# Layer 2, first pass: place numbers and turned-back weights read from PSUM, one-hots made 24 chunks ahead

### Which function is being tuned?

```python
def _gat_layer(x, src, dst, W, a_src, a_dst, concat):
    for h in range(W.shape[0]):
        Wh = x @ W[h]
        es = Wh @ a_src[h]
        ed = Wh @ a_dst[h]
        e = jax.nn.leaky_relu(es[src] + ed[dst], LRELU_ALPHA)
        att = _seg_softmax(e, dst, n)
        out = jax.ops.segment_sum(att[:, None] * Wh[src], dst, num_segments=n)
        outs.append(out)
    if concat:
        return jax.nn.elu(jnp.concatenate(outs, axis=-1))

def _rel_gcn_layer(x, src, dst, w, W):
    deg = jax.ops.segment_sum(w, dst, num_segments=n)
    norm = w / jnp.maximum(deg[dst], 1e-16)
    h = x @ W
    agg = jax.ops.segment_sum(norm[:, None] * h[src], dst, num_segments=n)
    return jax.nn.relu(agg)
```

### What was edited?

The place numbers 0 to 127, which were read as int16 from SBUF (`columns`), are copied once into a PSUM bank as float32 and read from there. The weights that TensorE turns back lie in PSUM already; `spread` now reads them there rather than from their copy in `G` (the copy is still made, since `sums` adds the weights too). The one-hot is made by a function of its own, 30 slots (24 chunks) before the spread of its chunk, and there are 28 buffers for one-hots rather than 6. Banks are given out anew: two rather than three for the sums, two rather than one for the weights turned back, bank 3 for the turned logits, bank 1 for all node blocks but the last; the waits follow.

```diff
-            R4, R3, RE, RN = 4, 3, 3, 6
+            R4, R3, RE, RN, EARLY = 4, 3, 3, 28, 3 * SLOTS
...
-            total_in = lambda b: banks[:, 4 + b % 3, 0:SUMS]
-            bank_of_block = lambda k: 7 if k % 2 else 1
+            total_in = lambda b: banks[:, 4 + b % 2, 0:SUMS]
+            weights_back = lambda b: banks[:, (2, 7)[b % 2], 0:BC * H]
+            places_in = banks[:, 6, 0:P]
+            logits_in = banks[0:64, 3, P:2 * P]
+            bank_of_block = lambda k: 1 if k < NB - 1 else 5
...
+            one_hot_at = {s - EARLY: c for s, c in chunk_at.items()}
...
                 def places(step):
                     if step == 0:
+                        ready["columns"] = do(e.tensor_copy(places_in, columns[:, 0:P]))
...
-                def spread(c):
+                def place(c):
                     b, j = divmod(c, BC)
                     if c == 0:
                         e.wait_ge(own, ready["places"])
                     if c >= RN:
                         e.wait_ge(e2_mm, c - RN + 1)
-                    e.tensor_scalar(OHN[c % RN], columns[:, 0:P], PLACE[:, b, j:j + 1], None, ALU.is_equal)
+                    e.tensor_scalar(OHN[c % RN], places_in, PLACE[:, b, j:j + 1], None, ALU.is_equal)
+
+                def spread(c):
+                    b, j = divmod(c, BC)
                     e.wait_ge(e2_a, b + 1)
                     row = G[:, c % RING, :]
                     rows = row[:, 0:D].rearrange("p (h k) -> p h k", h=H)
-                    e.tensor_tensor(rows, rows, row[:, D:D + H].unsqueeze(2).broadcast_to([P, H, K]), ALU.mult).then_inc(e2_spread, 1)
+                    a8 = weights_back(b)[:, j * H:(j + 1) * H]
+                    e.tensor_tensor(rows, rows, a8.unsqueeze(2).broadcast_to([P, H, K]), ALU.mult).then_inc(e2_spread, 1)
...
+                for step in range(3):
+                    places(step)
                 for p in range(PERIODS):
                     for q in range(SLOTS):
                         c = chunk_at.get(SLOTS * p + q)
                         if c is not None:
                             spread(c)
+                        c = one_hot_at.get(SLOTS * p + q)
+                        if c is not None:
+                            place(c)
...
-                        if p == 0 and q in (3, 4, 5):
-                            places(q - 3)
...
-                    e.transpose(banks[0:64, 2, 0:P], Z[b % 2], ident).then_inc(e2_zt, 1)
+                    if b >= 2:
+                        e.wait_ge(e2_m2, b - 1)
+                    e.transpose(logits_in, Z[b % 2], ident).then_inc(e2_zt, 1)
...
                 def turn_back(b):
                     e.wait_ge(e2_exp, b + 1)
-                    if b:
-                        e.wait_ge(e2_a, b)
-                    e.transpose(banks[:, 3, P:P + 64], DF[b % 2], ident[0:64, 0:64]).then_inc(e2_back, 1)
+                    if b >= 2:
+                        e.wait_ge(e2_a, b - 1)
+                        e.wait_ge(e2_spread, BC * (b - 1))
+                    e.transpose(weights_back(b), DF[b % 2], ident[0:64, 0:64]).then_inc(e2_back, 1)
...
-                    if j == 0 and b >= 3:
-                        e.wait_ge(r2_evicted, b - 2)
+                    if j == 0 and b >= 2:
+                        e.wait_ge(r2_evicted, b - 1)
...
-                    if k >= 2:
-                        e.wait_ge(r2_scores, k - 1)
+                    if 0 < k < NB - 1:
+                        e.wait_ge(r2_scores, k)
```

More of the change, by code:

```diff
@@ L1927, in logits_turned @@
                         e.wait_ge(e2_less, b - R3 + 1)
-                    e.activation(ZT[b % R3], banks[0:64, 2, 0:P], ACT.Copy).then_inc(e2_ztc, 1)
+                    e.activation(ZT[b % R3], logits_in, ACT.Copy).then_inc(e2_ztc, 1)
                 def expo(b):
@@ L1939, in turned_back @@
                     e.activation(G[:, s:s + BC, ROW:SUMS], WT[:, c0:c0 + BC].unsqueeze(2), ACT.Copy)
-                    e.activation(G[:, s:s + BC, D:D + H], banks[:, 3, P:P + 64].rearrange("p (c h) -> p c h", h=H), ACT.Copy).then_inc(e2_a, 1)
+                    e.activation(G[:, s:s + BC, D:D + H], weights_back(b).rearrange("p (c h) -> p c h", h=H), ACT.Copy).then_inc(e2_a, 1)
                 def weighed(c):
```

### Where does the old version spend its time?

How to read it: one execution, slowest core, us unless ns; L and a number is a source line. 1 busy time by engine, 2 the same in 40 slices (tenths; PEclk the granted TensorE clock), 3 DMA queues, 4 the chain that set the end, 5 groups by cost and what they waited for, 6 DMA issues and landing times.

```text
span 2433.6 us, 46917 instructions
## 1 busy us (share of the span) xinstructions
PE 2072.3 (85%) x11098; PEld 1634.7 (67%) x11098; DVE 1416.9 (58%) x5839; ACT 1301.2 (53%) x5135; POOL 1207.3 (50%) x1244
## 2 busy tenths in 40 slices
PE   3788887887377778777799999999899999999998
PEld 2465555565244445444368887888799999999997
DVE  5677787888266666666446666676534444334443
ACT  3677777776344444444236665676654444444443
POOL 3777777760577777776377777777130000000000
PEclk9997787879578787888899889799899999999999
DMA  3233333346545555554344444444630100000002
GB/s 95 61 90 77 102 104 102 103 123 165 152 114 134 133 130 132 129 134 128 89 107 106 114 116 108 118 117 109 263 141 27 30 27 27 12 17 26 27 27 66
DMA packets 195186, 236.37 MB, mean 97 GB/s; under 512 B 65600, under 2 KB 155198, under 8 KB 194782
## 3 DMA queue, kind: packets, MB, share of 16 engines
q0 software_dynamic: 50176, 131.74, 20.6%
q1 hardware_dynamic: 137924, 98.14, 13.7%
q10 hardware_dynamic: 6810, 3.40, 0.5%
HBM read 186.94 MB, written 46.19 MB: 96 GB/s over the span
## 4 chain that ended last, share of the span: by engine, by line
PE 57%; POOL 14%; issue 12%; DMA 7%; DVE 6%; ACT 2%; ACTq 1%; SPq 0%; DVEq 0%; POOLq 0%
POOL arena L234 14%; PE banks L3159 11%; PE banks L3155 11%; PE banks L1861 6%; PE banks L2221 5%; PE banks L3161 4%; PE banks L2277 4%; DMA arena<-h_table,arena 4%; PE banks L2765 2%; PE banks L2278 2%; PE banks L921 2%; PE banks L2280 1%; PE banks L886 1%; DMA arena<-gat_table,arena 1%; PE banks L889 1%
## 5 line engine op out<-in xcount | busy, mean ns | idle before, releaser
L234 POOL DMA_INDIRECT arena<-value_table,arena x392 | 401.9, 1025 | 211.0 <-DMA ed_table<-arena 91.8
L3155 PE MATMUL banks<-counts,u_parts 128*128 128x448 f32 x1323 | 488.7, 369 | 3.1 <-DVE u_parts L3292 3.1
L3159 PE MATMUL banks<-counts_even,u_parts 128*128 128x448 f32 x1323 | 486.0, 367 | 0.0
L234 POOL DMA_INDIRECT arena<-gat_table,arena x392 | 396.5, 1011 | 159.5 <-issue 89.7
L234 POOL DMA_INDIRECT arena<-h_table,arena x392 | 379.2, 967 | 119.5 <-issue 95.7
L3343 DVE CAST counts_even<-counts 128x448 fp32r<-128x448 bf16 x450 | 163.0, 391 | 317.5 <-PE banks L3159 292.7
L1861 PE MATMUL banks<-arena 128*128 128x265 f32 x784 | 303.5, 518 | 7.1 <-DVE arena L1750 3.6
L3155 PEld LDWEIGHTS banks<-counts,u_parts 128*128 128x128 f32 x1323 | 249.1, 188 | 24.4 <-ACT arena L2782 3.3
L3159 PEld LDWEIGHTS banks<-counts_even,u_parts 128*128 128x128 f32 x1323 | 249.1, 188 | 21.6 <-DVE counts_even L3343 0.3
L889 PEld LDWEIGHTS banks<-arena 128*128 128x128 f32 x784 | 174.6, 254 | 125.8 <-issue 116.8
L3265 ACT ACTIVATE counts_even<-counts 128x896 fp32r<-128x896 bf16 x123 | 117.3, 954 | 207.3 <-PE banks L3159 193.2
(11 more groups left out here) (325 smaller groups left out, 4344.5 us busy)
## 6 DMA issues: line engine op xcount, KB each, us to landing
arena<-ed_table SPq DMA_DIRECT2D x784, 0.5 KB
arena<-turned_rows SPq DMA_DIRECT2D x27, 448.0 KB, 3.4
adj_rows<-arena SPq DMA_DIRECT2D x5, 2400.0 KB
counts<-adj_rows SPq DMA_DIRECT2D x1, 7200.0 KB
sums_rows<-arena SPq DMA_DIRECT2D x49, 132.5 KB
adj_rows<-arena SPq DMA_DIRECT2D x4, 1600.0 KB, 8.9
arena<-h_table,arena POOLq DMA_INDIRECT x392
arena<-value_table,arena POOLq DMA_INDIRECT x392
```

Source lines behind the costliest of these rows:

```text
L234: return e.indirect_dma_start(into, None, table, bass.IndirectOffsetOnAxis(ap=index.bitcast(U32), axis=0))
L3155: e.matmul(banks[:, 2 * r, 0:HALFW], weight, C_odd[:, w0:w0 + HALFW], start=start, stop=stop)
L3159: x = e.matmul(banks[:, 2 * r + 1, 0:HALFW], weight, tile(n), start=start, stop=stop)
```

### How long did it take before?

| | |
|---|---|
| time, median of 3 | 2433.84 us (2432.21 to 2455.16) |
| the profiled execution | 2435.36 us, span 2433.6 us |
| PE busy over the span | 2072.3 us (85%) |
| DVE busy | 1416.9 us (58%) |
| ACT busy | 1301.2 us (53%) |
| POOL busy | 1207.3 us (50%) |
| the pass that changes | its gathers' first instructions lie near 628 us, its last spread is at 1172.5 us |

### What happened to the run time?

Run time went down by 1.0%.

The changed kernel takes 0.9895 of the time of the kernel before (95% interval 0.9868 to 0.9921): about 1% faster, 25.6 us of 2433.84 (2433.84 x 0.0105). Medians of all runs are 2421.06 us against 2445.72 us; most runs of the kernel before lie above the 2433.84 us that the prediction started from, so the ratio is the number to read. One execution of 5775.69 us at a granted clock of 0.335, of the kernel with the one-hot put back into SBUF, is slow and left out of the ratios.

The account below looks back on a forecast made before the run. GpSimd's gathers were taken to bound layer 2's first pass; four fifths of 31 us of stretch would go: 2433.8 - 25 = 2409 us, range 2400 to 2426, with run-out 1 us at most and new waits nothing.

Parts of the forecast that it names:

- What bounds the pass: Layer 2's first pass, about 628 to 1173 us: GpSimd bounds it, idle 0.30 us between gathers, its issue, never longer.
- What stretches the gathers: Same pass: a VectorE operation on SBUF only near a gather's start holds it up; one with a PSUM operand does not.
- Four fifths of 31 us: Over 392 gathers, undisturbed ones save about 31 us; other SBUF-only lines stay, so 25 us was expected to go.
- The run-out and the early one-hots: After the last gather: one-hots made 24 chunks ahead take out 0.28 us a chunk, 1 us at most.
- The new waits: Two banks of sums, freed banks of weights: the waits look for work a period old and cost nothing.
- The rival, slower by PSUM reads or by a ring that fills: PSUM reads slow VectorE and TensorE, or delayed logits let the 40-row ring stop gathers: 2465 us at 0.1 us/chunk; slower 0.06.

### Why was the prediction right?

It named 2409 us, that is a ratio of 0.990 to the 2433.84 us it started from; the measured ratio is 0.9895 (0.9868 to 0.9921). The times themselves were higher on both sides, 2421.06 us against 2445.72 us in the median.

**The main cause.** The change makes the kernel 1% faster because GpSimd, which paces this pass, is no longer held up in its gathers by VectorE's one-hots and products once these have one operand in PSUM. The 392 gathers of the pass sum to 401.9 us before and 376.7 us after, and the pass from first to last gather is shorter by the same 25.2 us. With both operands put back into SBUF, and all else of the change kept, the gathers summed to 407.8 us and the kernel took 0.9992 of the time of before (0.9959 to 1.0025).

**What bounds the pass: right.** The prediction took GpSimd for what bounds the pass. GpSimd's idle time between gathers was 0.30 to 0.32 us before each, and no longer, in both kernels. VectorE's busy time between the first and the last gather rose from 312.0 to 335.8 us, yet the stretch became 25 us shorter. It still waits 119.9 us before the line that needs gathered rows. The lines of the waits of the changed kernel from 600 to 1150 us (who waited for what, total us, times, longest us):

```profile
DVE arena L1712 <- issue: 119.9, 46, 5.5
...
POOL arena L234 <- issue: 84.7, 278, 0.3
```

L1712 is the first line that needs the rows of a batch; "issue" says that the profile names no releaser there, so that these waits end with the landing of gathers is read from the program. The wait of GpSimd is its bare issue, 0.30 us each.

**What stretches the gathers: right for the two lines, too simple as a rule.** The prediction said that a VectorE operation on SBUF alone near a gather's start holds it up, and one with a PSUM operand does not. Before the change 61 of the 103 gathers that met the one-hot or the product 0.115 us after their start were held (they took over 0.975 us; undisturbed ones take 0.945), after it one of 113. But other lines of the changed kernel do not obey. L1737 and L1739, which form the maxima, take two tensors from SBUF and one number per partition from PSUM, and held 15 of the 25 gathers that met them alone. L1714, with all operands in SBUF, held none of 15. So a single number per partition in PSUM is not enough to free the gathers, and not every operation on SBUF alone holds one; what sets L1714 apart is open.

The size of a hold is not that of one operation either. With both operands in SBUF one gather took 3.13 us: VectorE ran operations on SBUF alone back to back for 2.2 us after the gather's sensitive moment, and the gather waited for all of them. But 116 of the 144 held gathers of that kernel got in earlier: they ended 0.80 to 0.86 us after the end of one operation, while the next one on SBUF alone was already running. With the product alone put back the gathers' excess over 0.945 us each rose by 9.6 us, with the one-hot alone by 4.5 us, with both by 31.1 us, most of it in 30 gathers of over 1.3 us. With one of the two lines on PSUM no gather was held across a whole operation of that line, but with the product put back 7 were held across two small copies that read PSUM (L1788 and L1789). So why the two operands don't add up is in part open.

The Trainium skill, page "SBUF — State Buffer", section "SBUF: two separate sides", says that VectorE and GpSimd share one pair of SBUF ports, which one of them holds as a lock for a whole instruction. By it VectorE takes the pair in its 2-port modes, in which GpSimd can't write the descriptors of its DMAs, or with two SBUF inputs, though then only against a GpSimd operation that reads SBUF. The trace agrees in time: the gather of 3.13 us ended 0.82 us after the end of an operation of VectorE, and one of 1.41 us in the kernel before 0.83 us after. L1714, which has two SBUF inputs and held none of 15 gathers, does not fit, and the measurement decides. That the resource is that port is not seen in any run here; what is seen is that the place of the two lines' operands decides.

**Four fifths of 31 us: right, in part by luck.** The prediction expected four fifths of the gathers' excess to go, as other lines on SBUF alone stay; it had not counted them. 25.2 of the 31.5 us went. At the two lines the excess fell by 22.2 us, from 22.7 to 0.5, which alone would be seven tenths. At the other lines, which the change left as they were, it fell by 2.6 us, within the 3 us to which a sum repeats. Of the 6.3 us left, 5.6 us are gathers that met other lines, such as those of the scans and the maxima.

**The run-out and the early one-hots: not settled, and small.** The prediction gave at most 1 us to the one-hots made 24 chunks ahead, which were to shorten the run-out after the last gather. From the last gather of the pass to the first of the next it was 40.1 us before and 37.8 us after; but over kernels with early one-hots it spread from 37.8 to 41.5 us, and with late ones it was 41.7 us. With the one-hots made late and both operands in PSUM the kernel took 0.9868 of the time of before (0.9829 to 0.9907), no worse than the whole change. The 2.3 us are within the spread.

**The new waits: no cost that shows.** The prediction put the waits for the banks given out anew at nothing. With both operands back in SBUF, and these waits kept, the kernel took 0.9992 of the time of before.

**The rival, slower by PSUM reads or by a ring that fills: fell.** The prediction held a slower kernel possible if PSUM reads slowed VectorE and TensorE, or if the ring of 40 gathered rows filled. The one-hot did become slower, from 300 to 338 ns on average, while the product went from 280 to 272 ns; VectorE had the time. TensorE's busy time between the first and the last gather went from 371.9 to 358.2 us. GpSimd never waited longer than 0.32 us for a place in the ring. The rival's time was added up wrongly: 0.1 us for each of 392 chunks is 39 us, so 2473 us from 2433.8, or 2448 us with the gain of 25 us, and not 2465.

### What carries over to other kernels?

Where indirect gathers issued by GpSimd pace a stage, compare their mean with their median (1025 against 949 ns here): if the mean stands well above, and no gather is long that finds VectorE idle, look at where VectorE's operands lie. One tensor operand in PSUM, in a bank that is free or where TensorE has put the data already, freed the gathers here even where VectorE's operation got slower; a single number per partition in PSUM did not. One of two lines that run in turn can be most of it: against both in SBUF the excess fell by 26.6 us with the product alone on PSUM, by 21.5 us with the one-hot alone, and by 31.1 us with both.

### What did the runs show of the hardware that was not expected?

- The holds are not additive: 9.6 and 4.5 us for one operand each, 31.1 us for both. With both in SBUF gathers waited out several operations of VectorE in a row, and one took 3.13 us.
- A held gather mostly ended some 0.82 us after an operation of VectorE: with both operands in SBUF, 133 of 144 ended 0.80 to 0.86 us after the end of one.
- The type of the numbers made little difference: both operands in SBUF gave 402.8 us of gathers with float32 place numbers and 407.8 us with int16, 386.3 us with float32 in PSUM.
- The one-hot from SBUF holds up gathers although only one of its operands is a full tensor (the other is one number per partition): with the product in PSUM and the one-hot in SBUF, 9 of the 52 gathers that met the one-hot alone were held, and none of the 27 that met the product alone. The maxima, with two tensors in SBUF and one number per partition in PSUM, held 15 of 25 in the changed kernel.
